# One pool of PSUM banks for the maxima and all other jobs of a fused attention block, with the places of the jobs made anew

## The chip, the cores and the metric

The program runs on all eight cores of one Trainium2 chip, each core on its own 256 of the 2048 query tokens; the cores exchange nothing. The metric is the device time of the slowest core in microseconds (us), as the median of several executions. Lower is better.

## The reference

One transformer block in fp32: self-attention, cross-attention to a context, and a GEGLU feed-forward, each with a layer norm in front and a residual behind.

```python
x = _attn(_ln(x, g1, b1), _ln(x, g1, b1), Wq1, Wk1, Wv1, Wo1, bo1) + x      # 2048 keys
x = _attn(_ln(x, g2, b2), context, Wq2, Wk2, Wv2, Wo2, bo2) + x             # 1601 keys
x = _geglu_ff(_ln(x, g3, b3), Wp, bp, Wf, bf) + x

# _attn: 16 heads of 64
scores = jnp.einsum('bnhd,bshd->bhns', q, k) * scale
attn = jax.nn.softmax(scores, axis=-1)
out = jnp.einsum('bhns,bshd->bnhd', attn, v) ... @ Wo + bo
```

x is 2048 x 256, the context 1601 x 192, the feed-forward 1024 wide.

## The kernel before, in words

**Units and tiles.** A unit is a pair of heads of one attention layer: units 0 to 7 are layer 1 (16 tiles of 128 keys each), units 8 to 15 are layer 2 (13 tiles, the last of 65 keys). For every tile TensorE forms the scores of both heads (`scores`, L835 and L841: four matmuls of 256 columns), ScalarE takes their exponential into a ring of six buffers `probs` (`exp`, L1067), GpSimd adds them up (L808), and TensorE multiplies them with the values into `attn_out` (`weighted_values`, L855, the word `pv`). A `pv` takes every tile that has been left behind so far, so several tiles stand together; in step 0 of a unit whatever the unit before left is taken. The two heads of a `pv` lie in the two halves of the array's columns (weights of 64 columns, "128*64" in the rows); so do the matmuls of `sum` (L962). Every other matmul has weights of 128 columns, but for transposes.

**Jobs.** Between the tiles stand the jobs of the next unit T = u + 1: `q` (L944) and four chunks of keys `k0` to `k3` (L918), eight maxima `m0` to `m7` (`max_pair`, L872: two matmuls each, one for each head; VectorE reduces each over its columns, L1231), `row` (a transpose of the query maxima, L948, which waits for `query_max`, L1235, made once all 16 reductions are in), value jobs `v` (L932), context transposes `ctx` (L904), and of the unit before `sum` (the softmax's denominator) and `y` (the output projection, L970). Keys and queries are split in two parts for an exact fp32 product: ScalarE casts the high part (L1140, L1145), VectorE subtracts for the low part (L1298) and only that ends the use of the bank. VectorE also splits the weights: `wk`, `wv` (L1216, L1218).

**What sets the order.** Every engine walks one list, STEPS. A step is a tile and the jobs behind it, from the table PLACES (a row of text for each tile of a unit). Three stretches have no tiles and an order by hand for each of TensorE, VectorE and ScalarE: BETWEEN "start", "change" (between the layers) and "end". Each engine executes its part of the list in that order and waits by semaphores; SyncE's queue issues the DMAs in the order of the same list.

**Banks.** PSUM has eight banks: two of scores, three for the maxima (taken in turn, so that one waits for the reduction three before it), one for `attn_out`, two for work. The class Counts gives each job its bank: within units the two work banks in turn, between units these two and the two score banks, always the one whose last job is longest ago. A job in a bank waits (`taken`) until the job before it there has been read.

## Time and profile before

| | |
|---|---|
| median of 3 runs | 549.13 us (548.76 to 614.42) |
| profiled execution: its time, its span on the slowest core | 549.75 us, 547.7 us |
| spans of the eight cores | 545.8 to 547.7 us |
| busy: TensorE, VectorE, ScalarE, GpSimd | 97%, 68%, 56%, 53% |
| granted TensorE clock over the span | 0.993 to 1.000 of full speed |

The profile is of one execution. PE is TensorE's matmuls, PEld its weight loads (they overlap the matmuls), DVE VectorE, ACT ScalarE, POOL GpSimd, SP SyncE. Matmuls overlap in the records and their ends are modelled; what a matmul takes from the stream is therefore read as the distance from its start to the start of the next. An fp32 matmul that isn't of the type fp32r has two records.

### The profile page before, as it was taken

Reading aid. Unit: us, or ns where it says so; the run is one execution under the profiler, and the core shown is the slowest. Engines: PE = TensorE matmul, PEld = TensorE weight load, DVE = VectorE, ACT = ScalarE, POOL = GpSimd, SP = SyncE. Lnnn points to the kernel's source line nnn. Section 1 sums busy time; section 2 is a strip of 40 time slices with the busy share of each in tenths; the row PEclk is TensorE's granted clock in tenths of the full one; section 3 lists DMA queues with packets and bytes.
Section 4 is the critical chain, followed back from the end, with each engine's and each line's share of the span. In section 5 each row is a group of like instructions: output and inputs, shape, how many; then the busy total and the mean of one; then the engine's idle time right before and its main releaser. Section 6 shows DMA issues by size and latency. Waiting matters only on the chain.

```text
span 547.7 us, 9924 instructions; the slowest of 8 cores (545.8 to 547.7 us)
## 1 busy us (share of the span) xinstructions
PE 532.5 (97%) x3676; PEld 432.7 (79%) x3676; DVE 372.9 (68%) x658; ACT 306.5 (56%) x596; POOL 291.3 (53%) x228
## 2 busy tenths in 40 slices
PE   4999999999999999999999999999999999999997
PEld 4889877878778787787777988787878778776787
DVE  4784657767477574776945476579767686788874
ACT  4955546464554644546464557565565647466641
POOL 5330674747447375474868003846656565767700
PEclk9899999999999999999999999999999999999999
DMA  7541313032040220403211010322212154420000
GB/s 205 149 103 30 68 30 78 20 75 53 11 96 1 68 59 10 97 2 79 47 41 51 1 49 16 84 57 50 65 26 65 26 141 128 118 61 10 1 2 20
DMA packets 22558, 31.43 MB, mean 57 GB/s; under 512 B 3437, under 2 KB 15982, under 8 KB 22510
## 3 DMA queue, kind: packets, MB, share of 16 engines
q1 hardware_dynamic: 22510, 30.79, 22.7%
q8 instruction: 30, 0.49, 0.4%
q14 instruction: 18, 0.15, 0.1%
HBM read 15.53 MB, written 0.26 MB: 29 GB/s over the span
## 4 chain that ended last, share of the span: by engine, by line
PE 90%; DVE 5%; ACT 2%; DMA 1%; issue 1%; POOL 0%; SPq 0%; DVEq 0%; ACTq 0%
PE attn_out L855 19%; PE work L918 13%; PE work L932 11%; PE scores L835 11%; PE max_scores L872 10%; PE scores L841 9%; PE scores L932 3%; DVE part_max L1231 3%; PE work L970 2%; PE work L944 2%; PE max_scores L880 2%; PE max_scores L1041 2%; DMA v_sb<-x 1%; PE work L962 1%; PE scores L1022 1%
## 5 line engine op out<-in xcount | busy, mean ns | idle before, releaser
L808 POOL TENSOR_TENSOR sums<-sums,probs 128x512 f32<-128x512 f32 (+1 forms) x194 | 252.4, 1301 | 100.4 <-ACT probs L1067 91.2
L1067 ACT ACTIVATE probs<-scores 128x512 f32<-128x512 f32 (+1 forms) x232 | 133.4, 598 | 91.9 <-PE scores L841 74.0
L1231 DVE TENSOR_REDUCE part_max<-max_scores 128x1 f32<-128x512 f32 (+2 forms) x256 | 147.0, 626 | 27.3 <-PE max_scores L872 25.0
L835 PE MATMUL scores<-q_hi,k_both 128*128 128x256 f32 (+1 forms) x464 | 129.0, 302 | 0.4 <-ACT probs L1067 0.4
L841 PE MATMUL scores<-q_lo,k_one 65*128 65x256 f32 (+1 forms) x464 | 120.2, 283 | 0.0
L1298 DVE TENSOR_TENSOR k_both<-work,k_both 64x512 fp32r<-64x512 f32 (+2 forms) x128 | 80.8, 631 | 55.3 <-ACT k_both L1140 53.9
L835 PEld LDWEIGHTS scores<-q_hi,k_both 128*128 128x128 f32 (+1 forms) x464 | 87.0, 188 | 24.3 <-issue 18.9
L855 PE MATMUL attn_out<-probs,v_sb 128*64 128x256 f32 x824 | 103.9, 386 | 0.0
L841 PEld LDWEIGHTS scores<-q_lo,k_one 65*128 65x128 f32 (+1 forms) x464 | 87.3, 188 | 2.2
L1140 ACT CAST k_both<-work 64x512 fp32r<-64x512 f32 (+2 forms) x128 | 68.4, 534 | 36.2 <-PE work L918 35.1
L855 PEld LDWEIGHTS attn_out<-probs,v_sb 128*64 128x64 f32 x824 | 53.7, 136 | 34.2 <-issue 7.8
L872 PE MATMUL max_scores<-k_both,q_hi 128*128 128x512 f32 (+2 forms) x256 | 79.1, 387 | 0.7 <-DVE part_max L1231 0.4
L808 POOL TENSOR_TENSOR sums<-probs 128x512 f32<-128x512 f32 x16 | 20.6, 1286 | 109.4 <-ACT probs L1067 105.8
L872 PEld LDWEIGHTS max_scores<-k_both,q_hi 128*128 128x128 f32 x256 | 42.2, 189 | 9.9 <-DVE part_max L1231 4.2
L1152 ACT COPY v_sb<-work 128x512 f32<-128x512 f32 (+1 forms) x41 | 23.3, 571 | 41.1 <-PE work L932 40.9
L932 PE MATMUL work<-w_v_parts,xn_hi 128*128 128x256 f32 x208 | 38.6, 288 | 0.0
L932 PEld LDWEIGHTS work<-w_v_parts,xn_hi 128*128 128x128 f32 x208 | 31.4, 189 | 3.4 <-issue 1.9
L1298 DVE TENSOR_TENSOR q_lo<-work,q_hi 64x256 fp32r<-64x256 f32 x28 | 11.8, 421 | 26.0 <-ACT q_hi L1145 25.8
L1303 DVE RECIPROCAL sum_recip<-work 128x256 f32<-128x256 f32 x14 | 24.5, 1752 | 3.7 <-PE work L962 3.7
L1333 DVE TENSOR_TENSOR x_own<-x_own,work 128x512 f32<-128x512 f32 x14 | 9.6, 686 | 21.7 <-PE work L970 21.7
L918 PE MATMUL work<-xn_hi,w_k_hi 128*128 128x512 f32 x64 | 21.7, 419 | 1.0 <-POOL xn_lo L792 0.9
L1145 ACT CAST q_hi<-work 64x256 fp32r<-64x256 f32 x56 | 20.6, 367 | 2.5 <-PE work L944 1.8
(161 smaller groups left out, 731.5 us busy)
## 6 DMA issues: line engine op xcount, KB each, us to landing
k_one<-k_both SPq DMA_DIRECT2D x64, 128.0 KB, 2.3
k_one<-k_both SPq DMA_DIRECT2D x48, 100.0 KB, 2.2
v_sb<-x SPq DMA_DIRECT2D x4, 512.0 KB, 8.0
w_v<-wv SPq DMA_DIRECT2D x8, 256.0 KB, 2.8
w_q<-wqk SPq DMA_DIRECT2D x16, 128.0 KB, 2.7
w_k_raw<-wqk SPq DMA_DIRECT2D x16, 128.0 KB, 2.5
w_o<-wo SPq DMA_DIRECT2D x16, 128.0 KB, 2.0
v_sb<-wp SPq DMA_DIRECT2D x4, 512.0 KB, 6.0
```

The lines of the kernel that those rows point to most:

```text
L808: nc.gpsimd.tensor_tensor(acc, probs[0:rows, (g - 1) % RING, :] if t == 1 else acc, probs[0:rows, g % RING, :], ALU.add).then_inc(sums_add ...
L835: nc.tensor.matmul(dst, k_both[b][a][:, cut], q_hi[b][a][:, :], start=True, stop=False)
L841: last = nc.tensor.matmul(dst, k_one[b][a][:, cut], q_lo[b][:, a, :], start=False, stop=True)
L855: last = nc.tensor.matmul(out_bank[a * HALF:(a + 1) * HALF, 0:QUERIES], values_of(Q)[0:m, t, col:col + HALF], probs[0:m, g % RING, a * QUE ...
L872: nc.tensor.matmul(max_banks[n % 3][:, 0:width], q_hi[T % 2][a][:, i * P:(i + 1) * P], k_both[T % 2][a][:, start:start + width], start=Tru ...
L918: last = nc.tensor.matmul(work[:, 0:width], (w_k_hi, w_k_lo)[part // 2][0:rows, part % 2, :], src[0:rows, start:start + width], start=(n = ...
L932: last = nc.tensor.matmul(work[0:m, (t % 2) * QUARTER:(t % 2 + 1) * QUARTER], src[0:rows, t * P:t * P + m], w_v_parts[Q % 2][0:rows, part, :],
L1067: nc.scalar.activation(probs[0:m, g % RING, :], score_banks[g % 2][0:m, :], ACT.Exp, scale=SCALE).then_inc(probs_ready, 1)
L1140: last = nc.scalar.copy(k_both[T % 2][a][rows, start:start + width], work[rows, 0:width])
L1231: nc.vector.tensor_reduce(part_max[:, a * Q_TILES + i, j:j + 1], max_banks[n % 3][:, 0:width], AX.X, ALU.max).then_inc(max_taken, 1)
L1298: last = nc.vector.tensor_tensor(lo, work_of(job)[rows, 0:width], hi.bitcast(FP32), ALU.subtract)
L1303: nc.vector.reciprocal(sum_recip[:, :], work_of(job)[:, 0:QUERIES]).then_inc(taken(job), 1)
```

## The change

The three banks of the maxima join the pool. Each maximum is now two parts that get a bank and a number of their own like every other job. Within units the pool is five banks (two work banks, three of the former maxima), between units seven (with the score banks), always the one whose last job is longest ago. The semaphores `max_ready` and `max_taken` are gone: a part waits for its bank like a job (`taken(part)`), a reduction waits for `work_ready` and increments the semaphore of its bank. `query_max`, which waited for one count, now has a wait for each of the 16 parts of its unit. The warm-up transposes of TensorE go to `out_bank` as long as no tile has run.

All tables of PLACES are made anew, and the three orders of "change"; "start" and "end" keep theirs. No matmul, reduction, cast or DMA is added or removed. Groups of `pv` and `sum` that stand together without another job or tile between them, by the steps at which they stand:

| unit | before | after |
|---|---|---|
| 0 | 1, 3, 9, 14 | 4, 9, 15 |
| 1 to 6 | 0, 2, 5, 12, 14 | 0, 2, 5, 12, 13 |
| 7 (with the head of "change") | 0, 2, 6, 7, 10, 12, 15 | 0, 2, 7, 11, 15 |
| 8 | 2, 5, 11 | 5, 11 |
| 9 | 0, 2, 5, 10, 11 | 0, 1, 4, 9, 10 |
| 10, 11 | 0, 2, 5, 6, 10, 11 | 0, 6, 10, 11 |
| 12 | 0, 2, 5, 6, 10, 11 | 0, 3, 4, 5, 10, 11 |
| 13 | 0, 2, 5, 6, 10, 11 | 0, 2, 5, 6, 10, 11 |
| 14 | 0, 2, 5, 7, 10, 12 | 0, 2, 5, 7, 10, 12 |
| 15 (with the head of "end") | 0, 3, 5, 7, 12 | 0, 4, 7, 12 |
| all | 84 | 75 |

```diff
--- before.py
+++ after.py
...
 for _u in (1, 2, 3, 4, 5, 6,):
     PLACES[_u] = (
-        "wv q k0",
-        "k1",
-        "m0 k2 pv",
-        "m1 k3",
+        "k0 q k1 wv",
+        "k2",
+        "m0 k3 pv",
+        "m1",
         "m2",
-        "pv v0 pv",
-        "m3 lk",
-        "m4",
-        "qk",
-        "m5 v1",
-        "m6 v2",
-        "wk m7",
-        "sum pv row",
-        "ctx0",
-        "ctx1 pv",
-        "y wo v3",
+        "pv",
+        "v0 m3",
+        "m4 lk",
+        "m5 qk",
+        "v1",
+        "wk",
+        "m6 m7",
+        "v2 sum pv row wo",
+        "v3 ctx0 pv",
+        "",
+        "ctx1 y",
     )
...
 for _u in (8,):
     PLACES[_u] = (
-        "lk k0 q",
+        "k0 q",
         "v0 m0 k1 m1",
-        "k2 pv",
-        "m2 k3",
-        "lb2",
-        "pv m3 v1 m4",
-        "m5 v2",
-        "m6 v3",
-        "m7",
-        "",
-        "sum row",
-        "pv wk wo",
-        "y qk wv",
+        "k2",
+        "k3 m2",
+        "",
+        "pv m3 lk lb2 m4",
+        "m5",
+        "v1 v2 v3 m6",
+        "sum m7",
+        "",
+        "row",
+        "wo wk pv qk",
+        "wv y",
     )
...
 for _u in (10, 11,):
     PLACES[_u] = (
         "k0 q",
         "lk",
-        "m0 k1 pv",
-        "m1 k2 k3",
-        "m2",
-        "pv",
-        "m3 pv m4",
-        "qk v0 m5",
-        "v1 v2 m6",
-        "m7",
-        "sum wk pv v3 row",
-        "pv",
-        "y wo wv",
+        "m0 k1 k2",
+        "qk k3",
+        "v0",
+        "m1",
+        "m2 pv m3",
+        "m4",
+        "m5 v1",
+        "m6 v2 m7",
+        "sum wk pv row v3",
+        "pv wo",
+        "y wv",
     )
...
     "change": (
-        "sum pv v.4.0 yt.0 v.4.1 yt.1 v.4.2 v.4.3 v.4.4 v.4.5 lt.1.0 v.4.6 lt.1.1 v.5.0 q load_wv.7 v.5.1 "
-        "v.5.2 m.0 m.1 m.2 v.5.3 m.3 v.5.4 m.4 v.5.5 m.5 v.5.6 m.6 m.7 v.6.0 row v.6.1 v.6.2",
-        "rn.0 rn.1 yt.0 yt.1 stats.1.0 norm.1.0 stats.1.1 norm.1.1 bias.1 q m.0 m.1 m.2 m.3 wv.6 m.4 m.5 "
+        "sum pv v.4.0 yt.0 v.4.1 v.4.2 yt.1 v.4.3 v.4.4 v.4.5 load_wv.7 lt.1.0 v.4.6 lt.1.1 v.5.0 q v.5.1 "
+        "v.5.2 m.0 m.1 v.5.3 m.2 m.3 v.5.4 v.5.5 m.4 m.5 m.6 m.7 v.5.6 v.6.0 row v.6.1 v.6.2",
+        "rn.0 rn.1 yt.0 yt.1 stats.1.0 norm.1.0 stats.1.1 norm.1.1 bias.1 q m.0 m.1 wv.6 m.2 m.3 m.4 m.5 "
         "m.6 m.7",
         "out v.4.0 v.4.1 std.1.0 v.4.2 v.4.3 v.4.4 std.1.1 v.4.5 lt.1.0 lt.1.1 v.4.6 q v.5.0 v.5.1 v.5.2 "
-        "table.1 v.5.3 v.5.4 v.5.5 row v.5.6 v.6.0 v.6.1 v.6.2",
+        "v.5.3 table.1 v.5.4 v.5.5 v.5.6 v.6.0 row v.6.1 v.6.2",
     ),
     "end": (
         "pv sum warm.4 yt.0 yt.1 warm.5 lt.2.0 warm.6 lt.2.1",
@@ -411,45 +411,49 @@
     return steps + stretch("end", UNITS)
 
 
-WORK = ("turn", "ctx", "k", "q", "v", "row", "sum", "y", "yt", "lt")
+WORK = ("max", "turn", "ctx", "k", "q", "v", "row", "sum", "y", "yt", "lt")
 SPLIT = ("k", "q")
 
 
+def parts_of(job):
+
+    return [job + (a,) for a in range(2)] if job[0] == "max" else [job]
+
+
 class Counts:
 
 
     def __init__(self, steps):
-        self.number, self.bank, self.uses, self.split, self.max_number = {}, {}, {}, {}, {}
-        self.turned, self.value_last = {}, {}
-        used = [0] * 4
-        between = True
-        for step in steps:
-            between = step.tile is None
+        self.number, self.bank, self.uses, self.split = {}, {}, {}, {}
+        self.value_last = {}
+        used, last = [0] * 7, [-1] * 7
+        final = max(k for k, step in enumerate(steps) if step.tile is not None)
+        for k, step in enumerate(steps):
+            if step.tile is not None:
+                banks = (0, 1, 4, 5, 6)
+            else:
+                banks = range(4) if k > final else range(7)
             for job in step.jobs:
-                if job[0] == "max":
-                    self.max_number[job] = 2 * len(self.max_number)
-                if job[0] in WORK:
-                    n = self.number[job] = len(self.number)
-
-                    banks = range(4) if between else range(2)
-                    self.bank[job] = min(banks, key=lambda b: (self.last(b, n), b))
-                    used[self.bank[job]] += 1
-                    self.uses[job] = used[self.bank[job]]
+                for part in parts_of(job):
+                    if part[0] in WORK:
+                        n = self.number[part] = len(self.number)
+
+                        bank = self.bank[part] = min(banks, key=lambda b: (last[b], b))
+                        last[bank] = n
+                        used[bank] += 1
+                        self.uses[part] = used[bank]
                 if job[0] in SPLIT:
                     self.split[job] = len(self.split)
                 if job[0] == "v":
                     self.value_last[job[1]] = job
 
-    def last(self, bank, n):
-        return max((m for job, m in self.number.items() if m < n and self.bank.get(job) == bank), default=-1)
-
     def uses_before(self, bank, tile, steps):
 
         count = 0
         for step in steps:
             if step.tile == tile:
                 return count
-            count += sum(1 for job in step.jobs if self.bank.get(job) == bank)
+            count += sum(1 for job in step.jobs for part in parts_of(job) if self.bank.get(part) == bank)
 
 
 STEPS = schedule()
@@ -598,7 +602,7 @@
         score_banks = [psum(f"scores{n}") for n in range(2)]
         max_banks = [psum(f"max_scores{n}") for n in range(3)]
         out_bank = psum("attn_out")
-        work_banks = [psum(f"work{n}") for n in range(2)] + score_banks
+        work_banks = [psum(f"work{n}") for n in range(2)] + score_banks + max_banks
         ff_banks = max_banks + [out_bank]
 
         x_loaded = [sem(f"x_loaded{g}") for g in range(GROUPS)]
@@ -641,11 +645,9 @@
         probs_ready = sem("probs_ready")
         values_used = sem("values_used")
         sums_added = sem("sums_added")
-        max_ready = sem("max_ready")
-        max_taken = sem("max_taken")
         query_max_ready = sem("query_max_ready")
         work_ready = sem("work_ready")
-        work_taken = [sem(f"work_taken{n}") for n in range(4)]
+        work_taken = [sem(f"work_taken{n}") for n in range(7)]
         hi_ready = sem("hi_ready")
         keys_copied = sem("keys_copied")
         rows_placed = sem("rows_placed")
@@ -858,7 +860,7 @@
                                             start=(t == 0), stop=(t == LAYERS[layer].steps - 1))
                 last.then_inc(values_used, 1)
 
-            def max_pair(job):
+            def max_pair(job, unit_tiles):
                 _, T, j, i = job
                 start, width = LAYERS[layer_of(T)].max_chunks[j]
                 if j == 0 and i == 0:
@@ -866,25 +868,27 @@
                 if i == 0:
                     pe.wait_ge(taken(("k", T, j)), uses["k", T, j])
                 for a in range(2):
-                    n = COUNTS.max_number[job] + a
-                    if n >= 3:
-                        pe.wait_ge(max_taken, n - 2)
-                    nc.tensor.matmul(max_banks[n % 3][:, 0:width], q_hi[T % 2][a][:, i * P:(i + 1) * P],
+                    part = job + (a,)
+                    if uses[part] > 1:
+                        pe.wait_ge(taken(part), uses[part] - 1)
+                    if bank_of[part] in (2, 3) and unit_tiles > 0:
+                        pe.wait_ge(probs_ready, unit_tiles)
+                    nc.tensor.matmul(work_of(part)[:, 0:width], q_hi[T % 2][a][:, i * P:(i + 1) * P],
                                      k_both[T % 2][a][:, start:start + width],
-                                     start=True, stop=True).then_inc(max_ready, 1)
-
-            def keep_clock(transposes):
+                                     start=True, stop=True).then_inc(work_ready, 1)
+
+            def keep_clock(transposes, bank):
 
 
                 for _ in range(transposes):
-                    nc.tensor.transpose(max_banks[0][:, 0:P], ident[:, :], ident[:, :])
+                    nc.tensor.transpose(bank[:, 0:P], ident[:, :], ident[:, :])
 
             def work_job(job, unit_tiles):
                 kind, work = job[0], work_of(job)
 
                 if uses[job] > 1:
                     pe.wait_ge(taken(job), uses[job] - 1)
-                if bank_of[job] >= 2 and unit_tiles > 0:
+                if bank_of[job] in (2, 3) and unit_tiles > 0:
                     pe.wait_ge(probs_ready, unit_tiles)
                 if kind == "turn":
                     _, g, c = job
@@ -992,9 +996,9 @@
                     tiles += 1
                 for job in step.jobs:
                     if job[0] == "max":
-                        max_pair(job)
+                        max_pair(job, tiles)
                     elif job[0] == "warm":
-                        keep_clock(WARM[job[1]])
+                        keep_clock(WARM[job[1]], out_bank if tiles == 0 else max_banks[0])
                     elif job[0] in WORK:
                         work_job(job, tiles)
                     elif job[0] == "pv":
@@ -1009,7 +1013,7 @@
                     behind.append(step.tile)
 
 
-            keep_clock(20)
+            keep_clock(20, max_banks[0])
             pe.wait_ge(ff_weights_ready, FF_PIECES)
             pe.wait_ge(ff_input_hi, Q_TILES)
             pe.wait_ge(out_copied, UNITS)
@@ -1226,12 +1230,13 @@
 
                         dve.wait_ge(query_max_ready, T)
                     for a in range(2):
-                        n = COUNTS.max_number[job] + a
-                        dve.wait_ge(max_ready, n + 1)
-                        nc.vector.tensor_reduce(part_max[:, a * Q_TILES + i, j:j + 1], max_banks[n % 3][:, 0:width], AX.X,
-                                                ALU.max).then_inc(max_taken, 1)
+                        part = job + (a,)
+                        dve.wait_ge(work_ready, number[part] + 1)
+                        nc.vector.tensor_reduce(part_max[:, a * Q_TILES + i, j:j + 1], work_of(part)[:, 0:width], AX.X,
+                                                ALU.max).then_inc(taken(part), 1)
                     if (j, i) == (K_CHUNKS - 1, Q_TILES - 1):
-                        dve.wait_ge(max_taken, n + 1)
+                        for earlier in [max_job(T, n) + (a,) for n in range(Q_TILES * K_CHUNKS) for a in range(2)]:
+                            dve.wait_ge(taken(earlier), uses[earlier])
                         nc.vector.tensor_reduce(query_max[:, :], part_max[:, :, :], AX.X,
                                                 ALU.max).then_inc(query_max_ready, 1)
                 elif kind == "wk":
```

## Rows read from the trace of the kernel before

**Rows 1.** The page: span, TensorE's line, granted clock, and the chain by engine

```profile
span 547.7 us, 9924 instructions; the slowest of 8 cores (545.8 to 547.7 us)
...
PE 532.5 (97%) x3676; PEld 432.7 (79%) x3676; DVE 372.9 (68%) x658; ACT 306.5 (56%) x596; POOL 291.3 (53%) x228
...
PEclk9899999999999999999999999999999999999999
...
PE 90%; DVE 5%; ACT 2%; DMA 1%; issue 1%; POOL 0%; SPq 0%; DVEq 0%; ACTq 0%
```

**Rows 2.** Waits of TensorE: who waited, for whom, us in total, times, longest

```profile
PE work L948 <- DVE query_max L1235: 1.4, 3, 0.6
```

**Rows 3.** TensorE in time (start us, us, what), unit 5, steps 14 and 15

```profile
244.68 0.28 PE L841 MATMUL scores<-q_lo,k_one 65*128 65x256 f32 x1
244.89 1.08 PE L855 MATMUL attn_out<-probs,v_sb 128*64 128x256 f32 x8
...
246.13 0.28 PE L841 MATMUL scores<-q_lo,k_one 65*128 65x256 f32 x1
...
246.49 1.03 PE L970 MATMUL work<-w_o,o_norm 128*128 128x256 f32 x4
247.17 0.47 PE L932 MATMUL work<-w_v_parts,xn_hi 128*128 128x256 f32 x1
```

**Rows 4.** Chain in order of time (start us, us, what): one long group of pv

```profile
240.78 3.02 PE attn_out L855 x28
```

**Rows 5.** TensorE in time, unit 8, step 1: the value job behind its tile

```profile
331.55 0.28 PE L841 MATMUL scores<-q_lo,k_one 65*128 65x256 f32 x1
332.75 0.39 PE L932 MATMUL work<-w_v_parts,ctx_hi 128*128 128x256 f32 x1 [0.92 <-DVE k_both L1298]
```

**Rows 6.** TensorE in time, unit 8: last scores before the row, and the row

```profile
348.29 0.28 PE L841 MATMUL scores<-q_lo,k_one 65*128 65x256 f32 x1
348.91 0.27 PE L948 MATMUL work<-ident,query_max 128*4 128x128 f32 x1 [0.34 <-DVE query_max L1235]
```

**Rows 7.** VectorE in time, unit 8: low parts of k0 and q, and query_max

```profile
331.54 1.16 DVE L1298 TENSOR_TENSOR k_both<-work,k_both 64x400 fp32r<-64x400 f32 x2 [5.23 <-ACT k_both L1140]
333.07 0.86 DVE L1298 TENSOR_TENSOR q_lo<-work,q_hi 64x256 fp32r<-64x256 f32 x2 [0.37 <-ACT q_hi L1145]
...
348.60 0.17 DVE L1235 TENSOR_REDUCE query_max<-part_max 128x4 f32<-128x16 f32 x1
```

**Rows 8.** TensorE, then VectorE in time, the change of layers

```profile
316.13 0.71 PE L872 MATMUL max_scores<-k_both,q_hi 128*128 128x400 f32 x3
317.21 1.41 PE L872 MATMUL max_scores<-k_both,q_hi 128*128 128x400 f32 x3 [0.37 <-DVE part_max L1231]
...
316.58 2.98 DVE L1231 TENSOR_REDUCE part_max<-max_scores 128x1 f32<-128x400 f32 x6 [0.22 <-PE max_scores L872]
...
326.14 0.17 DVE L1235 TENSOR_REDUCE query_max<-part_max 128x4 f32<-128x16 f32 x1
```

**Rows 9.** The start: TensorE's two jobs, then what ScalarE and VectorE do

```profile
28.05 0.60 PE L896 MATMUL scores<-ident,v_sb 128*128 128x128 f32 x4
28.40 0.48 PE L932 MATMUL scores<-w_v_parts,xn_hi 128*128 128x256 f32 x2
...
27.31 0.78 ACT L1128 ACTIVATE probs<-scores,vec_cols 128x512 f32<-128x512 f32 x1
...
27.76 1.39 DVE L1298 TENSOR_TENSOR k_both<-work,k_both 64x512 fp32r<-64x512 f32 x2
```

**Rows 10.** TensorE in time, unit 1: a ctx job behind its tile

```profile
107.81 0.28 PE L841 MATMUL scores<-q_lo,k_one 65*128 65x256 f32 x1
108.20 0.65 PE L904 MATMUL work<-ident,ctx_stage 128*128 128x128 f32 x4
```

**Rows 11.** TensorE in time, unit 3: two pairs of maxima

```profile
163.46 0.64 PE L872 MATMUL max_scores<-k_both,q_hi 128*128 128x512 f32 x2
...
164.41 0.73 PE L872 MATMUL max_scores<-k_both,q_hi 128*128 128x512 f32 x2
```

More of the change, by code:

```diff
@@ L165 @@
     PLACES[_u] = (
-        "k0 k1",
+        "k0",
         "",
@@ L169 @@
         "",
+        "k1",
+        "",
         "k2",
-        "",
+        "sum pv",
+        "lk",
+        "k3 qk",
+        "wk",
+        "pv",
+        "",
+        "y wv",
+        "wo",
         "pv",
-        "sum",
-        "k3 lk",
-        "",
-        "pv",
-        "wo",
-        "pv qk",
-        "y wk",
-        "",
-        "wv pv",
     )
@@ L200 @@
     PLACES[_u] = (
-        "lk k0 q",
-        "v0 m0 k1 m1",
-        "k2 pv",
+        "k0 q k1",
+        "v0 m0 lk pv",
+        "m1 k2",
         "m2 k3",
-        "",
-        "pv m3 v1 m4",
-        "m5 v2",
-        "m6 v3",
+        "pv",
+        "m3 v1 m4",
+        "m5 v2 v3",
+        "m6",
         "m7",
-        "",
-        "sum row",
-        "pv wk wo",
-        "y qk wv",
+        "sum",
+        "row pv",
+        "wo wk",
+        "qk wv y",
     )
@@ L232 @@
     PLACES[_u] = (
-        "k0 q",
+        "k0 q k1",
         "lk",
-        "m0 k1 pv",
-        "m1 k2 k3",
-        "m2",
-        "pv lff0",
-        "m3 pv m4 lff1",
-        "qk v0 m5",
-        "v1 v2 m6",
-        "m7",
-        "sum wk pv v3 row",
-        "pv lff2",
-        "y wo wv lff3",
+        "m0 k2",
+        "k3 pv m1",
+        "pv m2",
+        "lff0 pv m3",
+        "m4 m5 lff1",
+        "v0 m6",
+        "",
+        "v1 m7 qk wv",
+        "sum pv wk row lff2",
+        "lff3 pv v2",
+        "v3 y wo",
     )
@@ L249 @@
         "k0 q",
-        "lk",
-        "m0 k1 pv",
-        "m1 k2 k3",
-        "m2",
-        "pv lff4",
-        "m3 pv m4 lff5",
-        "qk v0 m5",
-        "v1 v2 m6",
+        "lk k1",
+        "m0 k2 pv m1",
+        "k3 lff4",
+        "lff5 m2",
+        "m3 pv m4",
+        "pv",
+        "qk",
+        "m5 m6 v0",
         "m7",
-        "sum wk pv v3 row",
-        "pv",
-        "y wo wv",
+        "v1 sum wk v2 pv row",
+        "v3 pv",
+        "wv y wo",
     )
@@ L264 @@
     PLACES[_u] = (
-        "k0 q",
-        "k1",
-        "k2 pv",
+        "k0",
+        "q k1",
+        "pv k2",
         "m0 k3",
-        "m1",
-        "pv m2",
-        "lk m3 ff0",
-        "pv m4",
-        "m5 m6 ff1",
-        "m7",
-        "sum ff2 pv row wo",
-        "",
-        "pv y ff3",
+        "",
+        "m1 pv m2 pv",
+        "m3 ff0",
+        "m4 ff1 pv",
+        "m5 m6",
+        "m7 lk",
+        "sum pv row wo",
+        "",
+        "pv ff2 ff3 y",
     )
@@ L280 @@
     PLACES[_u] = (
+        "pv",
+        "",
         "ff4",
-        "",
-        "",
-        "sum ff5",
-        "",
-        "pv",
-        "",
-        "pv ff6 ff7",
-        "ff8 y",
-        "",
-        "",
-        "ff9",
-        "ff10 ff11",
+        "ff5",
+        "sum",
+        "",
+        "",
+        "pv ff6",
+        "ff7",
+        "y",
+        "ff8",
+        "ff9 ff10",
+        "ff11",
     )
```

30 lines of the change are left out of this document (15 added, 15 removed).

## The prediction, made blind

> **What bounds the kernel now.** I read the page first. TensorE is busy 532.5 of 547.7 us, at full clock but for the first of the 40 slices, and the chain that ended last is 90% TensorE and 5% VectorE [rows 1]. So the time is the length of TensorE's stream plus what it waits. Since ends of matmuls are modelled, busy time doesn't tell waits apart, so I read the timeline by distances from start to start. A fp32r matmul of 256 columns takes 0.12 us of the stream wherever its neighbours are of its kind. Then the list of TensorE's waits: 1.4 us for `query_max` is the largest that a bank or a reduction causes inside the units [rows 2]; the distances show a little more. Adding up every distance beyond the usual one of its kind between 31 us and the end stretch, I find some 11 us in all: about 2.0 in unit 8, 2.3 in the change, 1.0 in unit 0, 1.1 in unit 14, 1.0 in unit 15 (there TensorE waits for exponentials), 1.2 around units 6 and 7, and some sixteen of 0.1. That is all that any order or any bank could win from waits.
>
> A second cost stands in the timeline. Around a group of two tiles of `pv` the distance from the score matmul before it to the second one after it is 246.13 - 244.68 = 1.45 us [rows 3]. Two score distances are 0.24, and eight records of `pv` are 8 x 3.02 / 28 = 0.86 [rows 4]. The rest, 0.34, is the price of going to the 64-column form and back, once per group, whatever its length. A `y` job, fp32 as well but of 128 columns, takes no such price: its four records of 0.215 fill its distance to the job behind it [rows 3].
>
> **The change, part by part.** The sum is made against the profiled execution, 549.75 us, which lies 0.6 above the median of 549.13.
>
> *Groups.* I went through both tables. There are 84 groups of `pv` and `sum` before and 75 after: one fewer in units 0, 8 and 15, two fewer in 7, 10 and 11. Each is on TensorE's path, where it is bound by its own stream: 9 x 0.34 = 3.06. A `row` right behind a group halves its return; unit 9 loses one such place, +0.1. Together -2.95.
>
> *Unit 8.* Its first value job waits in the second work bank for VectorE's low part of k0: 332.75 - 331.55 is 1.20 instead of 0.12, so 1.08 [rows 5]. In the pool it gets a bank that only waits for an old row, which is free: the first maximum now waits 0.2 for q instead (ScalarE's cast ends just before q's low part at 333.07 [rows 7]). The row waits 348.91 - 348.29 - 0.12 = 0.50 [rows 6]. TensorE's own work ahead of the row would end at 348.9 less 1.08, 0.50 and one group, 347.0. VectorE, from q at 333.07, needs 0.86, three low parts of 1.16, sixteen reductions of 0.50 (2.98 for six [rows 8]) and 0.17 [rows 7]: 345.5 if it never idles. So the row comes near 347.2, 1.7 earlier, 1.4 of it beyond the group counted above. Bounds 0 (VectorE idles as now) and 1.9. -1.4.
>
> *The change of layers.* The maxima start at 316.13 and wait for reductions three banks back, 0.5 at the first [rows 8], 2.1 together up to the row. Seven banks remove these waits, but the row stands behind the same VectorE: it begins at 316.58 and ends with `query_max` at 326.14 [rows 8], and 8.0 of those 9.6 us are sixteen reductions, over 1 a weight split that stays. I take 0.3 for its gaps. Nothing is late next but that row. `yt.1` one value job later reaches VectorE ahead of nothing that waits now. Bounds: -2.1 if I misjudge VectorE, +0.5 if the later `yt.1` delays `lt.1.1`. -0.3.
>
> *The start,* whose order stays while its banks change. Going seven banks round, `turn.3.0` falls on the bank of `turn.2.1`, which ScalarE leaves at 27.31 + 0.78 = 28.09, and `v.0.1` on that of `k.1`, which VectorE leaves at 27.76 + 1.39 = 29.15; TensorE is there at 28.05 and 28.40 [rows 9]. That is 0.75 plus the release; 0.3 of it is given back where k.2 waits for GpSimd anyway. Bounds 0 and 1.2. +0.6.
>
> *Unit 0 and unit 1.* In unit 0 k3 comes before the last maxima, so VectorE, which its row waits for, has a little less behind it: -0.3. In unit 1 the ctx job waits behind VectorE's reciprocal, 108.20 - 107.81 - 0.12 = 0.27 [rows 10]; two of five banks away, that goes: -0.3. Bounds for the two, 0 and -1.3.
>
> *Pairs of maxima.* A second pair soon behind a first takes 0.73 instead of 0.64 [rows 11], since its bank is released just in time; about sixteen such. Five banks spare about half: -0.7, bounds 0 and -1.6.
>
> *Moved jobs.* Within TensorE's stream a job costs the same at any step. `k` earlier, `wk` before m6 and m7 in units 1 to 6: I followed VectorE's queue job by job with the rows' durations. In units 1 to 5 `query_max` is ready about 2.4 us before its row; in unit 6, which has no value jobs, the row waits about 0.4 as now; in unit 14 and 9 VectorE ends with the row, as now. `load_k` moves behind or ahead of the k copies in SyncE's queue (unit 7: ahead, so these wait for the last key matmul, one tile). Its load lands before `wk`, or VectorE waits there with nothing urgent behind it. `load_wv.7` in "change" waits for the split of wv.6, ahead of which the row's DMA isn't due: nothing. Unit 15 leaves seven tiles of `pv` to one group; tiles 1 to 7 then run at ScalarE's pace, which is a little slower than TensorE's; that wins a group but waits 0.4 more by my count; the two casts moved out of its first step give that back. 0, bounds -0.5 and +2.
>
> *New waits.* `query_max` had one wait and has sixteen. The profile has no such stretch on VectorE. Below: nothing, if the waits for parts long reduced are dealt with while the last reduction (0.5 to 0.69) is still in the engine. Above: the piece of 0.14 that lies between `query_max`, done at 348.77, and the matmul it releases at 348.91 [rows 6, 7], taken fifteen times, 2.1 us a unit. It counts in the six places where the row waits for VectorE (units 0, 6, 8, 9, 14 and the change). I take 0.1 each, near the lower end, since all but the last two are satisfied early: +0.6. The Trainium skill (Advanced Engine Details and Errata, Network/Comms) puts reading a semaphore from a sequencer at 50 to 100 ns; by it the fifteen would be 0.75 to 1.5 us a place, 4.5 to 9 in the sum, and the time 548 to 553. No row of this trace shows fifteen in sequence.
>
> Sum: -2.95 - 1.4 - 0.3 + 0.6 - 0.6 - 0.7 + 0.6 = -4.75. 549.75 - 4.75 = 545.0 for the profiled execution, 544.4 for the median.
>
> **Rivals.** *A: VectorE keeps the rows where they are* and the deeper pool only lets maxima pile up behind it, so that value jobs and sums, which used to have two banks of their own, wait for reductions five jobs back. For it: all the long waits of TensorE end with VectorE, which is 68% busy. Against: in most units VectorE has idle time before the row. Then only the groups remain, less some new waits of 1 to 3 us: 547 to 549. Chance 0.20.
>
> *B: the sixteen waits stand on the path,* and it gets slower. VectorE handles them one after another behind the last reduction. At 2.1 us in six places this is +12.6 instead of +0.6: 556.4. It decides against the change from (4.75 + 0.6) / 6 = 0.9 us a place, 0.06 a wait. For it: fifteen more things stand in VectorE's queue just ahead of the step that the row waits for. Against: they are for past events but the last. Chance 0.10.
>
> *C: more is won,* since the banks are what is short. The distances that could be a bank's are 1.1 in unit 8, 2.1 in the change, 1.6 in the pairs, about 0.7 in unit 14 and 0.3 in unit 1, 5.8 in all; with 3 for the groups and nothing lost anywhere, 549.1 - 8.8 = 540.3. Against: the wait that recurs is for `query_max` [rows 2], VectorE's work and no bank. Chance 0.08. This is what the Trainium skill (Perfetto Trace Analysis, Optimizing Tensor Performance, Matmuls) would have one expect, which lets independent groups rotate through banks so that the emptying of one lies beside the matmuls of the next.
>
> *D: the tables don't save the groups,* since TensorE would only wait elsewhere for exponentials or reductions: 547.5 to 549.5. Chance 0.05, its range as A's.
>
> **The numbers.** My forecast has 0.57. A median tells about 2% from no change, 11 us here: 538.1 and 560.1. Faster needs more than C's usual size: 0.04. Slower needs B at almost its full price together with new waits: 0.04. The range reaches down to 541, where unit 8, the pairs and unit 0 give all they can, and up to 549.2, to hold A and D; B above it and half of C below are left out.
>
> **What would show it.** Groups: `pv` distances as now, 75 of them. Unit 8: no idle before its first L932, the row about 18.2 us behind the unit's first score. Change: the L872 waits gone, `query_max` still the releaser of its row. Start: L932 at about 29.2 instead of 28.40. Waits: idle of 0.1 to 0.2 before L1235's successor; if it is 1 us or more, B is right. I would be wrong where a reduction or cast releases a bank late in the units of layer 2, whose tiles come every 1.9 us.

## The result: 547.4 us, where 544.4 was forecast

| | before | after |
|---|---|---|
| median (8 executions each) | 549.23 us | 547.44 us |
| profiled execution: time, span | 549.75, 547.7 us | 545.60, 543.5 us |
| first score of unit 0 to the end, on each core | 496.8 to 497.2 us | 492.5 to 493.3 us |

The ratio on record is 0.9961, 95% interval 0.9951 to 0.9971, which is 2.1 us (1.6 to 2.7) faster; the two medians lie 1.8 apart. By the 2% bound that is no change. (Executions in which one die ran at a lower clock are left out of all ratios.) The profiled execution agrees with the sum, 545.6 against 545.0. The median does not. So there are two questions: which terms of the sum were wrong though their total came out, and why most executions are 2 us longer than the profiled one.

The page of the changed kernel, for [rows 1]:

```profile
span 543.5 us, 10053 instructions; the slowest of 8 cores (541.6 to 543.5 us)
...
PE 527.6 (97%) x3676; PEld 434.2 (80%) x3676; DVE 378.4 (70%) x658; ACT 307.3 (57%) x596; POOL 292.1 (54%) x228
...
PE 90%; DVE 4%; ACT 2%; DMA 1%; issue 1%; POOL 0%; DVEq 0%
...
L843 PE MATMUL scores<-q_lo,k_one 65*128 65x256 f32 (+1 forms) x464 | 120.2, 283 | 1.0 <-DMA q_lo<-max_rows 1.0
```

TensorE's busy time is 4.9 lower, the span 4.2. Two things are new. There are 129 more instructions, 128 of them waits of VectorE: fifteen more waits make eight more instructions ahead of each of the sixteen `query_max`. And a score matmul waits 1.0 us for the row's DMA, which was nowhere in the page before.

TensorE in time (start us, us, what): `turn.3.0` and `v.0.1` in the start ([rows 9]), the row of the change ([rows 8]), and of unit 8 the first value job behind its score, the last score and the row ([rows 5, 6]):

```profile
26.84 0.66 PE L900 MATMUL work<-ident,v_sb 128*128 128x128 f32 x4
27.90 0.50 PE L936 MATMUL work<-w_v_parts,xn_hi 128*128 128x256 f32 x2 [0.40 <-DVE k_both L1303]
...
323.65 0.27 PE L952 MATMUL work<-ident,query_max 128*4 128x128 f32 x1 [1.31 <-DVE query_max L1240]
...
328.76 0.28 PE L843 MATMUL scores<-q_lo,k_one 65*128 65x256 f32 x1
328.87 0.28 PE L936 MATMUL work<-w_v_parts,ctx_hi 128*128 128x256 f32 x1
...
344.08 0.28 PE L843 MATMUL scores<-q_lo,k_one 65*128 65x256 f32 x1
344.77 0.27 PE L952 MATMUL work<-ident,query_max 128*4 128x128 f32 x1 [0.41 <-DVE query_max L1240]
```

VectorE in time: the low part of k.1 in the start, and the last reduction and `query_max` of unit 8 ([rows 9, 7]):

```profile
26.45 1.39 DVE L1303 TENSOR_TENSOR k_both<-work,k_both 64x512 fp32r<-64x512 f32 x2
...
343.76 0.57 DVE L1235 TENSOR_REDUCE part_max<-work 128x1 f32<-128x402 f32 x1
344.45 0.17 DVE L1240 TENSOR_REDUCE query_max<-part_max 128x4 f32<-128x16 f32 x1
```

The value job follows its score by 0.11 instead of 1.20. The row still waits, 344.77 - 344.08 - 0.12 = 0.57. In the change the bank waits are gone and the row waits 1.47 for `query_max` in their place. In the start `v.0.1` comes 1.06 behind `turn.3.0` instead of 0.35: it waits for the end of k.1's low part at 27.84, as forecast.

VectorE, GpSimd and TensorE in time, the last steps of unit 14:

```profile
491.93 1.75 DVE L1308 RECIPROCAL sum_recip<-max_scores 128x256 f32<-128x256 f32 x1
493.71 1.54 DVE L1311 TENSOR_TENSOR o_norm<-o_raw,sum_recip 128x256 f32<-128x256 f32 x1
...
493.70 2.68 POOL L810 TENSOR_TENSOR sums<-sums,probs 128x512 f32<-128x512 f32 x2 [1.06 <-ACT probs L1071]
...
495.35 1.10 PE L974 MATMUL max_scores<-w_o,o_norm 128*128 128x256 f32 x4 [0.94 <-issue]
```

The same in the kernel before:

```profile
498.43 0.42 DVE L1306 TENSOR_TENSOR o_norm<-o_raw,sum_recip 128x256 f32<-128x256 f32 x1
...
498.81 3.13 POOL L808 TENSOR_TENSOR sums<-sums,probs 128x512 f32<-128x512 f32 x2 [0.76 <-ACT probs L1067]
```

`y` now waits 1.0 for `o_norm` (the normalisation of the attention output, VectorE's product that `y` reads), which lasts 1.54. Before it lasted 0.42, and the next sum of GpSimd began 0.38 after it. Now it starts 0.01 behind a sum of GpSimd.

### The profile page after: what moved, and what is told of

Read it like the earlier page. It is cut to its first block, busy times and chain, and to the rows that moved or that the text cites. A ratio compares the mean times of both kernels' runs of the same rounds, so it can differ in the third digit from the quotient of the medians.

```text
span 543.5 us, 10053 instructions; the slowest of 8 cores (541.6 to 543.5 us)
## 1 busy us (share of the span) xinstructions
PE 527.6 (97%) x3676; PEld 434.2 (80%) x3676; DVE 378.4 (70%) x658; ACT 307.3 (57%) x596; POOL 292.1 (54%) x228
## 4 chain that ended last, share of the span: by engine, by line
PE 90%; DVE 4%; ACT 2%; DMA 1%; issue 1%; POOL 0%; DVEq 0%
PE attn_out L857 20%; PE scores L837 11%; PE scores L843 9%; PE max_scores L922 9%; PE max_scores L936 6%; PE max_scores L876 5%; PE work L936 5%; PE work L922 4%; PE work L876 4%; PE scores L936 3%; DVE part_max L1235 2%; PE max_scores L1045 2%; PE max_scores L948 1%; PE max_scores L974 1%; PE max_scores L884 1%
## 5 line engine op out<-in xcount | busy, mean ns | idle before, releaser
L1235 DVE TENSOR_REDUCE part_max<-max_scores 128x1 f32<-128x512 f32 (+2 forms) x150 | 87.9, 626 | 12.5 <-PE max_scores L876 11.8
L1303 DVE TENSOR_TENSOR k_both<-max_scores,k_both 64x512 fp32r<-64x512 f32 (+2 forms) x84 | 53.0, 631 | 41.8 <-ACT k_both L1144 40.8
L1235 DVE TENSOR_REDUCE part_max<-work 128x1 f32<-128x512 f32 (+2 forms) x99 | 59.3, 625 | 12.2 <-PE work L876 11.8
L1144 ACT CAST k_both<-max_scores 64x512 fp32r<-64x512 f32 (+2 forms) x84 | 44.9, 534 | 15.7 <-PE max_scores L922 14.5
L876 PE MATMUL max_scores<-k_both,q_hi 128*128 128x512 f32 (+2 forms) x150 | 47.4, 373 | 0.0
L1303 DVE TENSOR_TENSOR k_both<-work,k_both 64x512 fp32r<-64x512 f32 (+2 forms) x42 | 26.4, 628 | 20.6 <-ACT k_both L1144 20.1
L876 PE MATMUL work<-k_both,q_hi 128*128 128x512 f32 (+2 forms) x99 | 34.2, 378 | 0.7 <-DVE part_max L1235 0.6
L1144 ACT CAST k_both<-work 64x512 fp32r<-64x512 f32 (+2 forms) x42 | 22.3, 531 | 7.9 <-PE work L922 7.3
L936 PE MATMUL max_scores<-w_v_parts,xn_hi 128*128 128x256 f32 x128 | 22.9, 282 | 0.0
L936 PEld LDWEIGHTS max_scores<-w_v_parts,xn_hi 128*128 128x128 f32 x128 | 18.8, 189 | 0.3
```

What stands on the lines that cost most here:

```text
L876: nc.tensor.matmul(work_of(part)[:, 0:width], q_hi[T % 2][a][:, i * P:(i + 1) * P], k_both[T % 2][a][:, start:start + width], start=True, ...
L936: last = nc.tensor.matmul(work[0:m, (t % 2) * QUARTER:(t % 2 + 1) * QUARTER], src[0:rows, t * P:t * P + m], w_v_parts[Q % 2][0:rows, part, :],
L1144: last = nc.scalar.copy(k_both[T % 2][a][rows, start:start + width], work[rows, 0:width])
L1235: nc.vector.tensor_reduce(part_max[:, a * Q_TILES + i, j:j + 1], work_of(part)[:, 0:width], AX.X, ALU.max).then_inc(taken(part), 1)
L1303: last = nc.vector.tensor_tensor(lo, work_of(job)[rows, 0:width], hi.bitcast(FP32), ALU.subtract)
```

## The experiments

Each ratio is against the kernel before, run on the same chip beside it; 0.001 is 0.55 us.

| kernel | ratio, 95% | first score to end, 8 cores |
|---|---|---|
| the change, again | 0.9961 (0.9947 to 0.9974) | 492.6 to 493.9 |
| pool only | 1.0013 (1.0000 to 1.0025) | 495.4 to 497.3 |
| tables only | 1.0914 (1.0897 to 1.0930) | 542.8 to 547.8 |
| old banks in the start | 0.9933 (0.9916 to 0.9950) | 492.5 to 494.0 |
| loads later | 0.9935 (0.9918 to 0.9952) | 492.5 to 493.2 |
| reciprocal in PSUM | 0.9903 (0.9881 to 0.9926) | 490.6 to 492.4 |
| few waits | 0.9919 (0.9903 to 0.9935) | 492.3 to 492.3 |
| fetch moved | 0.9933 (0.9921 to 0.9944) | 492.4 to 492.5 |
| double waits | 0.9951 (0.9936 to 0.9965) | 493.4 to 493.7 |
| more groups | 0.9985 (0.9971 to 1.0000) | 494.3 to 497.6 |
| four edits | 0.9876 (0.9858 to 0.9894) | 490.3 to 490.6 |
| five edits | 0.9882 (0.9856 to 0.9907) | 489.5 to 489.9 |

**The change again.** No edit.

> The changed kernel once more, unchanged, for a profile that has a core whose clock was at half for the longer time near 11 to 20 us. Its one profile so far (545.6) has no such core; the median of eight executions is 547.4, and its slowest core is nearly always such a core. Theory S (the start): on such a core the first score of unit 0 comes about 2 us later than on a core with the shorter drop (before: 0.5 to 1.0 later), and from that score to the end it takes 492.5 to 493.3 as all cores did. Theory B (the body): the first score comes at 50 to 51 and the time from it to the end is 494 to 496. Median 547.2 to 547.6 by both.

Measured 548.1 (before 550.0). Spans and granted clocks of four of its cores:

```profile
core 0: 543.5 us, clock 0.996
core 1: 541.6 us, clock 1.000
...
core 6: 546.3 us, clock 0.993
core 7: 542.1 us, clock 1.000
```

TensorE's clock is granted in full (2.4 GHz) from 4 to 8 us on, and on some cores falls to half (1.2 GHz) for 3.4 or 6.8 us at 11 to 14 us, during the warm-up; which core gets which differs from run to run. Sorted by that (by each core's mean granted clock: 1.000, 0.996 to 0.997, 0.990 to 0.995), the spans of all cores in this experiment average 545.5, 546.5 and 547.7 before (no fall, short, long) and 542.0, 543.5 and 545.0 after. So cores gained 3.5, 3.0 and 2.7 us, and the time, the slowest of eight and 2.1 around it, is nearly always a core with a long fall. The first profiled execution of the change had no long fall: that is a large part of why it agreed. Core 6 shows both theories at once. Its first score comes at 52.42, 1.7 later than any before, and from there it takes 493.9, where core 4 takes 492.55.

**Pool without tables, tables without pool.** The changed kernel with the old PLACES and the old orders of "change"; the kernel before with the new ones.

> The changed kernel's pool, warm-up bank and waits, with the tables and orders of the kernel before. No group of pv and sum is saved: 84 groups. By the terms of my prediction, without the groups (-3.0), the table's share of unit 8 and of unit 0 (-0.9): about -0.9 against the kernel before, 548.3. By what the two traces show so far (start 0.7 later, more on a core with a long drop of the clock): start +0.7 to +2, pairs of maxima -0.7, unit 8's value job -1.1, change 0: 548.5 to 549.5, no gain. Rival: the pool is what wins and the tables add nothing: 547.4 as the whole change.

> The kernel before with its banks and waits, and the new tables and orders. 75 groups. Theory: the groups need no pool, -3.0, the banks of the start are the old ones, the waits of pairs, of unit 8 and of the change remain, and some tables that put maxima close together wait for the bank three before: 546 to 547.5, body 493.5 to 495 and a first score at 50.2 to 50.7 on a core with a long drop of the clock. Rival: the new tables were made for seven banks and stall in the old ones, 549 and above.

The pool alone: 551.1 against 550.0. Seven cores show a second fall of the clock, in the change of layers. TensorE in time on core 0, the row and the value job behind it:

```profile
324.84 0.27 PE L952 MATMUL work<-ident,query_max 128*4 128x128 f32 x1 [1.36 <-DVE query_max L1240]
325.72 0.39 PE L936 MATMUL work<-w_v_parts,ctx_hi 128*128 128x256 f32 x1 [0.61 <-ACT v_sb L1156]
```

The same by stretch: us, then busy us and records of TensorE, its loads, VectorE, ScalarE and GpSimd, granted clock, DMA share, GB/s.

```profile
324.00:326.00 2.00, 0.55 (x3) 0.37 (x4) 0.56 (x2) 0.85 (x3) 0.00 (x0) 0.99 0.00 0
326.00:329.40 3.40, 3.40 (x18) 3.40 (x18) 0.00 (x0) 0.72 (x2) 0.00 (x0) 0.50 0.00 1
```

TensorE waits twice, is busy 0.55 of 2 us, and has 1.2 GHz for the next 3.4. Core 6 has the same two waits (1.37 and 0.61) and the same 0.55, and its clock stays in full: the waits alone don't settle whether it falls. That core takes 495.4 from the first score; the others 496.8 to 497.3. So on the one core that shows it the pool is worth 1.4 or more in the body, and elsewhere the fall takes it back. The tables alone lose 50 us. TensorE's waits there (total, times, longest):

```profile
PE max_scores L872 <- DVE part_max L1231: 16.4, 23, 1.7
PE work L918 <- DVE k_both L1298: 15.8, 11, 1.8
```

Besides these waits the clock falls two to five more times for 3.4 us on every core, within the units. My expectation missed both runs; of the tables the rival was right, that they were made for the pool and stall in the old banks. Pool and tables are one change; neither is a part that can be had alone.

**Old banks in the start.** `apart = ((4, 5, 6) if part[0] == "max" else range(4)) if not started else banks`

> The changed kernel, but in the first stretch, up to the first tile, the jobs get the banks of the kernel before: work in two work and two score banks, maxima in the other three. Only the banks of that stretch differ. Theory S: the wait of v.0.1 for k.1 goes (0.7) and so does what a long drop of the clock costs in addition (about 1.5 to 2): median 544.8 to 545.5. Rival: only the 0.7 comes back, 546.7. If the start's banks matter for nothing: 547.4.

From the job q to the first score it is 32.7 to 33.0 us on cores with no fall or a short one and 33.1 to 33.2 with a long one, where the changed kernel has 33.5 to 33.8 and 34.3. The 34.3 is a single core. Over the profiled executions of all kernels here, the banks of the change give 33.54 on average with no fall and 34.05 with a long one (21 and 23 cores), the old banks 32.82 and 33.34 (10 and 12 cores). So the start costs the change 0.7, whatever the clock did; the half of theory S that a long fall costs the new banks more is not borne out. The ratio's 0.28%, 1.5 us, is wide enough to hold 0.7. That leaves the rest of the gap to the body.

**Loads later.** `lff2` from unit 12's step 10 to behind `y`, `lff3` to unit 13's step 0.

> The changed kernel with the two loads of feed-forward weights of 512 KB that it issues within 2 us behind the row's own small DMA at the end of unit 12 issued 1 to 4 us later (behind y and behind the first key job of unit 13). Theory L: these loads share the DMA engines with the row and make it land late on some cores, for which the first scores of unit 13 wait 0.4 to 1.6 us. Then the time from the first score to the end is within 0.3 on all cores, 492.2 to 492.8, where the changed kernel has 492.5 to 493.9, and the median is 0.4 to 1.0 lower than the changed kernel's. Rival: the row lands late for another reason, and the spread between cores stays as it is.

The waits at unit 13 stay on all cores, but none is over 0.66 where the changed kernel has up to 1.74. The loads make a late row later; they don't make it late. What does is in the records of single DMA packets. The row's DMA is four packets of 512 bytes. In the kernel before all four start within 0.06 us, 0.6 ahead of the unit's first score. In the changed kernel three do, and the fourth starts 0.1 to 1.4 later, on each core right behind a packet of 8 KB of the queue that fetches instructions. Core 6 of the change again, SyncE and TensorE in time:

```profile
446.92 0.66 SPq L733 DMA_DIRECT2D q_lo<-max_rows  x1
447.62 0.91 SPq L763 DMA_DIRECT2D v_sb<-wp  x2
...
448.80 0.47 PE L837 MATMUL scores<-q_hi,k_both 128*128 128x256 f32 x1
450.84 0.35 PE L843 MATMUL scores<-q_lo,k_one 65*128 65x256 f32 x1 [1.58 <-DMA q_lo<-max_rows]
```

And its DMA queues from 448.8 to 449.7 (packets, MB, share):

```profile
q14 instruction: 1, 0.01, 2.1%
```

That packet starts at 449.35 and takes 0.31; the row's fourth starts at 449.65.

**Fetch moved.** Behind VectorE's first memsets: `for _ in range(32): dve.wait_ge(consts_set, 1)`.

> The changed kernel with 32 more waits on VectorE, all for its own first memset, placed behind it while it idles for x (from 0.9 to 4.9 us). Nothing else differs, but all that VectorE does comes 16 to 32 instructions later in its program. Theory F (fetch): the row of unit 13 lands late because a packet of 8 KB that fetches VectorE's instructions falls on the same 2 us and one of the row's four packets of 512 bytes stands behind it (0.2 to 1.4 us late). The added instructions bring that fetch some 10 us ahead of the row. Then the first scores of unit 13 don't wait on any core, the time from the first score to the end is 492.0 to 492.4 on all eight, and the median falls by 0.4 to 1.5. Rival L (the feed-forward loads behind the row, which stay): spread and waits stay as they were, 492.5 to 493.9.

This adds 16 instructions to VectorE's program (10069 instructions of all engines) and nothing to any other engine's. The packet now starts 4.2 ahead of the unit's first score, where it was from 0.8 ahead to 0.6 behind, the four packets of the row start together, and all eight cores take 492.4 to 492.5. Core 5:

```profile
448.34 0.47 PE L837 MATMUL scores<-q_hi,k_both 128*128 128x256 f32 x1
448.65 0.28 PE L843 MATMUL scores<-q_lo,k_one 65*128 65x256 f32 x1
```

The ratio falls by 0.28%, 1.5 us. Theory F holds for the cause of the delay, and the loads of theory L at most make it larger. The average core with a long fall is now 2.15 above one with none, as in the kernel before (2.0 to 2.3). In the changed kernel it was 2.7 to 3.1. (Unit 9 got 0.3 longer here, its row waiting for VectorE; that I did not follow.)

**Few waits, double waits.** `last_in[bank_of[earlier]] = earlier`, then one wait for each bank; and a second line `dve.wait_ge(work_ready, number[earlier] + 1)` under each of the sixteen.

> The changed kernel, whose query_max waits once for each bank with the bank's last count (five to seven waits) instead of sixteen times. My prediction's term (0.1 us in six places): 0.3 to 0.6 less than the changed kernel. Rival B (0.14 a wait and more): 1.4 us a place, 5 us and more. Rival N (waits for past events are dealt with while the last reduction runs): no change, and the piece from the last reduction's start to query_max's start is the same in both.

> The changed kernel, whose query_max waits twice for each of the 16 parts: for its reduction, as now, and for the matmul that made it, 32 waits. Now the distance from the start of the last reduction to that of query_max is 0.70 in layer 2 and 0.81 in layer 1, 0.10 more than with the one wait of the kernel before. If waits for past events are dealt with under the running reduction: still 0.7 to 0.8, and the rows of units 0, 6, 8, 14 come at most 0.1 later. If each extra wait costs VectorE 0.05 or more: 0.8 us more at each of these rows, 4 to 5 us in the time.

From the start of the last reduction to that of `query_max`: one wait 0.60, sixteen 0.70, in every unit of layer 2. Few waits give 0.60 to 0.80 there, and 0.1 more than sixteen in units 0, 8 and 9; there the last reduction's own wait isn't the last in line, which is the likely reason but wasn't tried by itself. Double gives 0.79 to 0.88 and in three units 1.10 to 1.23. Unit 8 with few waits:

```profile
344.35 0.57 DVE L1235 TENSOR_REDUCE part_max<-work 128x1 f32<-128x402 f32 x1
345.15 0.17 DVE L1243 TENSOR_REDUCE query_max<-part_max 128x4 f32<-128x16 f32 x1 [0.23 <-DVE part_max L1235]
```

So most waits for past events are dealt with under the running reduction, and rival B, which needs 0.9 a place, is out. Few waits gain all the same, 0.42%, with rows that are 0.1 later. What it gains is unit 13, 23.25 us without the collision: 94 instructions fewer had moved the fetch as well. Taken for the price of waits, that ratio would have misled.

**More groups.** A `pv` more at step 9 of units 1 to 6.

> The changed kernel with a sixth group of pv in each of units 1 to 6, at step 9, so that the same matmuls stand in six groups instead of five: 81 groups instead of 75. My term of the prediction (0.34 a group, on the path): units 1 to 6 are 6 x 0.34 = 2.0 us longer together. Rival: in units where VectorE or ScalarE sets the end (unit 6), a group is hidden beside their wait: 1.7. If a group cost nothing (the gain came from the banks): 0.

Units 1 to 5 are 0.34, 0.37, 0.36, 0.36 and 0.36 longer, 1.8 together, unit 6, where others set the pace, 0.03 shorter: the rival that expected a hidden group there was right. On core 0 the collision at unit 13 held the scores for 2.1 us, and the clock then fell (granted clock 0.50, busy 3.40 of 3.40):

```profile
451.40:454.80 3.40, 3.40 (x11) 3.21 (x12) 0.00 (x0) 1.43 (x3) 0.00 (x0) 0.50 0.79 292
```

Its unit 13 took 26.99 instead of 23.7. A late packet can cost twice, but need not: core 6 of the run below with the reciprocal in PSUM, with 1.99 us without a matmul at the same place where this core had 1.95, kept the full clock.

**Reciprocal in PSUM.** `nc.vector.reciprocal(total, total)` and `tensor_tensor(o_norm, o_raw, total)` with `total` the bank of the sum.

> The changed kernel, but the reciprocal of the softmax denominator is written back to its PSUM bank, and the normalisation reads it there, so that this one operation of VectorE (o_norm) no longer has two inputs in SBUF; the bank is released 0.4 us later. Theory P: o_norm lasts 0.4 alone and up to 1.54 where it starts just behind a GpSimd sum, since it waits for that sum's end; with one input in PSUM it lasts 0.3 to 0.45 everywhere, and the waits of y at unit 6 (0.9) and unit 14 (1.1) go. Gain 1.0 to 2.0 where it isn't given back in unit 15, whose tiles run at ScalarE's pace; given back there, 0.5 to 1.0. Rival: o_norm is long for another reason (its wait for ScalarE's copy), and both its times and the waits stay: 0.

Units 6 and 14 are 0.94 and 0.99 shorter and nothing is given back. `o_norm` and the sum beside it, as in unit 14 above, and `y`:

```profile
495.70 0.42 DVE L1313 TENSOR_TENSOR o_norm<-o_raw,max_scores 128x256 f32<-128x256 f32 x1
...
495.68 2.97 POOL L811 TENSOR_TENSOR sums<-sums,probs 128x512 f32<-128x512 f32 x2 [1.05 <-ACT probs L1072]
...
496.32 1.13 PE L975 MATMUL max_scores<-w_o,o_norm 128*128 128x256 f32 x4
```

**Four and five edits.** Old banks in the start, loads later, reciprocal in PSUM and few waits; then also `ff0 ff1` of unit 14 from steps 6 and 7 to step 11.

> Four edits on the changed kernel at once: the old banks in the first stretch, the two loads later, the reciprocal kept in PSUM, and the few waits. If the parts add (-1.5 for the start, -0.4 to -1.0, -0.5 to -2.0, 0 to -0.6): 2.4 to 5 us below the changed kernel, 542.5 to 545 where the changed one has 547.4. Rival: the gains are given back in unit 15 and in waits on the start's clock: 545 to 546.

> The kernel with the four edits, and in unit 14 the two splits ff0 and ff1 go from steps 6 and 7 to step 11, behind the row, so that VectorE's reductions aren't held up. Theory: the wait of a maximum for its bank there (0.74 + 0.1) and what the row waits go, 0.8 us, and unit 14 takes 23.2 instead of 24.0: 542.7 where the four gave 543.5. Rival: the two splits then delay the normalisation of unit 13 and y waits, or a later split is late in unit 15: no gain or up to 1 us worse.

With four it is 543.5, against 550.5, 0.85% below the changed kernel. The four ratios taken one by one would give 1.5%: they don't add, as two of the edits, the later loads and the few waits, act on the same wait of unit 13. In the traces the parts are 0.7 in the start, 1.9 by the reciprocal and 0.4 to 1.8 by core in unit 13. With five, unit 14 takes 23.13 instead of 24.0 and the median is 542.6 against 549.7; the ratio doesn't show that gain, as one of its six executions took 546.9 and the other five 542.1 to 542.9. Both beat the changed kernel clearly.

## Why the prediction was right and where it failed

Without the start's term the sum was -5.35 for the stretch from the first score to the end. The cores of the changed kernel took about 3 to 4.6 less there, and 4.5 less where the fetch was moved. So the 545.6 of the profiled execution met the sum in part by luck, with no long fall of the clock on any core. Term by term:

*The groups* (-2.95): right in the price, 0.36 each where they were added; unit 11, which lost two and has the same matmuls as before, is 0.73 shorter. Unit 15 lost one and is no shorter (about 47.5 before and after), since it waits for exponentials. The Trainium skill (TensorEngine Tiling (Array Packing), Tiling Modes) says that a change of tiling mode drains TensorE. A price per group whatever its length, 0.36 here, fits that; no run shows the drain itself.

*Unit 8* (-1.4): the value job's 1.08 went as said. The row waits as long as before, and the first maximum waits 0.23 for q, so -1.0 beyond the group.

*The change* (-0.3) won about 0.5 (the stretch from the last score of unit 7 to the first of unit 8 is 0.06 shorter and holds one more tile of `pv`, 0.43), VectorE setting the row as said. *The start* (+0.6) was right in place and size, +0.7. *Unit 1's ctx* (-0.3): 0.34 gone. *Unit 0* (-0.3): nothing; its row waits 0.97 for VectorE.

*New waits* (+0.1 a place): exact, 0.10 for fifteen waits. By the Trainium skill's 50 to 100 ns a semaphore (Advanced Engine Details and Errata, Network/Comms) it would, as an estimate, have been 0.75 to 1.5; the runs decide against using that figure for waits behind a running operation. But this term counted the waits as time only, see below.

*Pairs of maxima* (-0.7, bound -1.6) was mis-sized. Before, 29 places of 0.1 stood behind a maximum, 2.8 us. After, 3 of them are left. I counted only second pairs close behind a first; the single 0.1 between a pair and the next score was a bank as well, and went. -2.6. (With the old tables in the pool 3 places are left too, so the banks did it.)

*Moved jobs* (0, bounds -0.5 and +2) is the first of two steps that failed. I followed VectorE's queue with one duration for each operation. In unit 14 `o_norm` landed on a GpSimd sum, and `y` waits 1.0 for it. The maxima behind `ff0` and `ff1` wait 0.84 for their banks, but the old order lost 0.8 at its last maxima too, so this was a gain not made and no new loss. Unit 14 is 0.9 longer. Unit 6 is 0.3 longer, with 0.9 of waits for `o_norm` (0.4 before) and 0.5 for ScalarE's exponential, while its row waits 0.1 instead of 0.45. In my queue `o_norm` had its short duration everywhere. It has not: over both kernels' fourteen full-sized ones it ends 0.28 after the GpSimd sum beside it ends, or 0.42 after its own start where that is later. The Trainium skill (SBUF — State Buffer, SBUF: two separate sides) says that a VectorE operation with two SBUF inputs and a GpSimd operation that reads SBUF exclude each other for the whole instruction. The trace agrees: 0.42 alone or with one input in PSUM, up to 1.54 behind a sum of 1.28. The subtractions from a PSUM bank (64x400) keep 0.57 to 0.58 each beside such sums.

*What the sum left out* is the second failed step, and the larger. I costed the new waits as time and never as instructions. 128 more in VectorE's program (861 records where 733 were) moved the fetch of its program onto the row of unit 13: 0.35 to 1.7 us by core, 1.5 in the ratio. The forecast's 4.75 exceeds the measured 2.1 by 2.6: 1.5 of it is this fetch, 0.9 is the body without it (-4.5 where the sum had -5.35), 0.1 the start. The terms above, one by one, come to about 1.5 more than those 4.5. Unit 9 (0.35 with the moved fetch) and distances of 0.1 to 0.2 inside key jobs of units 9, 12 and 14 (0.7 together) are part of that; the rest is open. And *the step from the profiled execution to the median* failed by itself: the sum holds for a core, the time is the slowest of eight, and I subtracted the same 0.6 as before without asking whether the change widens the spread of cores. The median came 1.8 above the profiled execution instead.

The rivals: the median, 547.4, lies in the range of A (547 to 549), and A was right that VectorE keeps the rows of unit 0, 8 and the change; but more was won than the groups it left, and other things ate it. B is out, and D holds for unit 15 alone. C's extra gain, in the pairs, was real; the moved jobs and the fetch ate it.

Open: why the fetch's packet comes up to 1.4 us later on some cores than on others of the same execution. Those with a long fall of the clock are over-represented. The loads beside it account for about 1.1 of the largest. Open too is what decides that the clock falls after one of two like waits.

## What to carry to other kernels

Count what a change adds to each engine's program as well as its time, and look for a DMA of a few small packets that an engine waits for: added instructions anywhere ahead can put a fetch in front of it. Before a VectorE operation is moved, see what GpSimd does at its new place, if it has both inputs in SBUF; writing one of them to PSUM frees it. On several cores forecast the slowest one: average the cores by granted clock, and ask what each term does to the late ones.

## What the runs showed of the hardware

- Fifteen more waits for past events ahead of an operation cost 0.10 us behind a running reduction; sixteen more again cost 0.1 to 0.2 in most units and 0.4 to 0.5 in three.
- One of the four 512-byte packets of a row started only as an 8 KB packet of instruction fetch ended, 0.1 to 1.4 us late, and what waited for it was 0.35 to 1.7 late.
- After two waits with 0.55 us busy in 2 us the granted clock was 0.50 for 3.4 us on seven cores and stayed at 1.00 on the eighth. After 1.95 us without a matmul it fell on one core, after 1.99 us at the same place it stayed at 1.00 on another. After the single wait of 1.47 (the changed kernel's row in the change) it fell on none.
- `o_norm`, two SBUF inputs: 0.42 us alone, 0.64 to 1.54 behind a GpSimd sum, then 0.27 to 0.29 past the sum's end; 0.42 beside the same sums with one input in PSUM.
